# Laying out the maxima, the last body and the last remainder of an eight-core Macaron transformer block anew

## What was changed

- In the two bodies with 10 units, one unit goes behind the second scores and one behind the fourth product; two are left at the end of the body. Bodies with 8 units or fewer keep their order.
- The last body (cycle 29) and the two steps behind the loop become one hand-written sequence: the scores of the second last step come ahead of the remainder products of the steps before, and the block's remainder products and the output product of block 6 are moved.
- The last step's float32 exponential is taken in two halves, and its remainder by VectorE alone, in two halves. GpSimd no longer takes a share of it.
- For the last block, the output product goes ahead of the transposes of the sums, and the copy of the products is done in two halves.
- 13 dummy matmuls instead of 18 behind the last block, 3 instead of 4 behind the last transposes, and 3 new ones ahead of the last remainder products.
- In the second feed-forward part, the first hidden chunk multiplies the high part of its input before the low part is there.

```diff
 WARM_STEP = 2
-WARM_END = 18
-WARM_LAST = 4
+WARM_END = 13
+WARM_LAST = 3
+WARM_WAIT = 3
 SCORE_ROWS = DK + 2
...
 DOUBLE_CYCLES = range(1, SINGLE, 2)
+LAST_DOUBLE = DOUBLE_CYCLES[-1]
...
+UNIT_SLOTS = ("first scores", "second scores", "first product", "second product", "third scores", "third product",
+              "fourth scores", "fourth product", "remainders")
+def units_behind(cycle, what):
+    units = units_of_double(cycle)
+    room = {"second scores": len(units) > 8, "fourth product": len(units) > 9, "remainders": 2}
+    at = 0
+    for slot in UNIT_SLOTS:
+        n = int(room.get(slot, 1))
+        if slot == what:
+            return units[at:at + n]
+        at += n
+def maxima_behind(cycle, *slots):
+    return [("max", unit) for what in slots for unit in units_behind(cycle, what)]
 def jobs_of(cycle):
-    units = [("max", unit) for unit in units_of_double(cycle)]
-    return (shifts_due(cycle) + units[:1] + sums_due(cycle) + units[1:6] + products_due(cycle) + units[6:])
-JOBS = [job for cycle in DOUBLE_CYCLES for job in jobs_of(cycle)] + [("sums", BLOCKS - 1), ("out", BLOCKS - 1)]
+    return (shifts_due(cycle) + maxima_behind(cycle, UNIT_SLOTS[0]) + sums_due(cycle)
+            + maxima_behind(cycle, *UNIT_SLOTS[1:8]) + products_due(cycle) + maxima_behind(cycle, UNIT_SLOTS[8]))
+JOBS = [job for cycle in DOUBLE_CYCLES for job in jobs_of(cycle)] + [("out", BLOCKS - 1), ("sums", BLOCKS - 1)]
 JOB_INDEX = {job: n for n, job in enumerate(JOBS)}
...
-            for t in range(EARLY, STEPS):
+            for t in range(EARLY, STEPS - 1):
                 remainder(t)
...
                         act.wait_ge(lo_share_ready, SHARED.index(t - 2) + 1)
+                if t == STEPS - 1:
+                    for k in range(KPS):
+                        nc.scalar.activation(Pf[:, t % 2, QB * k:QB * (k + 1)], scores[:, k, :],
+                                             ACT.Exp).then_inc(exp_done, 1)
+                    return
                 nc.scalar.activation(Pf[:, t % 2, :].rearrange("p (k q) -> p k q", k=KPS), scores,
...
                 act.wait_ge(product_done, SPB * (g + 1))
+                if g == BLOCKS - 1:
+                    for a in range(2):
+                        own = slice(OWN * a, OWN * (a + 1))
+                        nc.scalar.copy(U[:, own], UB[:, own]).then_inc(u_copied, 1)
+                    return
                 nc.scalar.copy(U, UB).then_inc(u_copied, 1)
...
+            def row_sums(full):
+                link(nc.vector.reduce_sum(qsum[:, :], full.rearrange(
+                    "p (t i o) -> p t i o", t=TPB, o=32)[:, :, 0:2, 0], AXX))
+                return nc.vector.reciprocal(rsum[:, :], qsum[:, :])
+            def add_products(full):
+                for a in range(2):
+                    for u in range(OWN_TILES):
+                        q = OWN_TILES * a + u
+                        last = nc.vector.scalar_tensor_tensor(
+                            X[:, u, :], full[:, P * q:P * (q + 1)], rsum[:, q:q + 1], X[:, u, :],
+                            ALU.mult, ALU.add)
+                    if a == 0:
+                        link(last)
+                return last
+            def last_remainder():
+                t = STEPS - 1
+                dve.wait_ge(product_done, t + 1 - RING)
+                for k in range(KPS):
+                    part = slice(QB * k, QB * (k + 1))
+                    dve.wait_ge(exp_done, t + 1 + k)
+                    nc.vector.tensor_tensor(Pl[:, t % RING, part], Pf[:, t % 2, part], Ph[:, t % RING, part],
+                                            ALU.subtract).then_inc(lo_share_ready, 1)
             def job(kind, n):
...
                 elif kind == "sums":
-                    link(nc.vector.reduce_sum(qsum[:, :], full.rearrange(
-                        "p (t i o) -> p t i o", t=TPB, o=32)[:, :, 0:2, 0], AXX))
-                    last = nc.vector.reciprocal(rsum[:, :], qsum[:, :])
+                    last = row_sums(full)
                 elif kind == "out":
...
                         dve.wait_ge(x_biased, OWN_TILES)
-                    for a in range(2):
-                        for u in range(OWN_TILES):
-                            q = OWN_TILES * a + u
-                            last = nc.vector.scalar_tensor_tensor(
-                                X[:, u, :], full[:, P * q:P * (q + 1)], rsum[:, q:q + 1], X[:, u, :],
-                                ALU.mult, ALU.add)
-                        if a == 0:
-                            link(last)
+                    last = add_products(full)
                 last.then_inc(job_free, 1)
...
             for cycle in DOUBLE_CYCLES:
-                units = units_of_double(cycle)
                 for due in shifts_due(cycle):
                     job(*due)
-                for unit in units[:1]:
+                for _, unit in maxima_behind(cycle, UNIT_SLOTS[0]):
                     unit_job(unit)
...
                     job(*due)
-                for unit in units[1:6]:
+                for _, unit in maxima_behind(cycle, *UNIT_SLOTS[1:8]):
                     unit_job(unit)
...
                 share(2 * cycle + 1)
+                if cycle == LAST_DOUBLE:
+                    share(2 * cycle + 2)
+                    share(2 * cycle + 3)
                 for due in products_due(cycle):
                     job(*due)
-                share(2 * cycle + 2)
+                if cycle < LAST_DOUBLE:
+                    share(2 * cycle + 2)
                 if block_ends(cycle + 1):
                     copy_sums((cycle + 1) // CPB - 1)
-                for unit in units[6:]:
+                for _, unit in maxima_behind(cycle, UNIT_SLOTS[8]):
                     unit_job(unit)
-                share(2 * cycle + 3)
+                if cycle < LAST_DOUBLE:
+                    share(2 * cycle + 3)
             share(STEPS - 2)
-            share(STEPS - 1)
+            last_remainder()
             copy_sums(BLOCKS - 1)
-            job("sums", BLOCKS - 1)
-            job("out", BLOCKS - 1)
+            dve.wait_ge(job_full, len(JOBS))
+            row_sums(job_banks[JOB_INDEX["sums", BLOCKS - 1] % 2]).then_inc(job_free, 1)
+            dve.wait_ge(job_free, len(JOBS) - 1)
+            add_products(job_banks[JOB_INDEX["out", BLOCKS - 1] % 2]).then_inc(job_free, 1)
             for what, i in AFTER:
...
                 gate, _, up = hidden_banks(k, n)
+                if k == len(HIDDEN_STEPS) - HC:
+                    wait_hi(pe, "T2", 0)
+                    for full, w in ((gate, 0), (up, 1)):
+                        nc.tensor.matmul(full, w_t[:, w, P * c:P * (c + 1)], XT[:, columns], start=True, stop=False)
+                    wait_emptied(pe, "T2", 0)
+                    for full, w, done in ((gate, 0, gate_full), (up, 1, up_full)):
+                        nc.tensor.matmul(full, w_t[:, w, P * c:P * (c + 1)], XTL[:, columns], start=False, stop=True
+                                         ).then_inc(done, 1)
+                    return
                 for full, w, done, emptied in ((gate, 0, gate_full, silu_ready), (up, 1, up_full, h_ready)):
...
                     b, c = divmod(i, HC)
-                    wait_emptied(pe, "T" + what[1], b)
+                    if (what, i) != ("H2", 0):
+                        wait_emptied(pe, "T" + what[1], b)
                     hidden(HIDDEN_STEPS.index((what, i)), c, columns_of(what, b))
...
                     for q in range(TPB):
+                        if n == BLOCKS - 1 and q == OWN_TILES:
+                            pe.wait_ge(u_copied, n + 2)
                         head = 2 * n + q // OWN_TILES
...
                     pe.wait_ge(const_ready, 6)
-                pe.wait_ge(lo_ready, s + 1)
-                if s in SHARED:
-                    pe.wait_ge(lo_share_ready, SHARED.index(s) + 1)
+                if s < STEPS - 1:
+                    pe.wait_ge(lo_ready, s + 1)
+                    if s in SHARED:
+                        pe.wait_ge(lo_share_ready, SHARED.index(s) + 1)
                 if js == 0 and s >= SPB:
...
                     first, final = js == 0 and k == 0, js == SPB - 1 and k == KPS - 1
+                    if s == STEPS - 1:
+                        pe.wait_ge(lo_share_ready, len(SHARED) + k)
                     hi, lo = (part[:, s % RING, QB * k:QB * (k + 1)] for part in (Ph, Pl))
...
                 around(what, i)
-            for cycle in DOUBLE_CYCLES:
-                units, t, s = units_of_double(cycle), 2 * cycle, 2 * cycle - 2
+            def find_maxima(cycle, slot):
+                for due in maxima_behind(cycle, slot):
+                    job(*due)
+            for cycle in DOUBLE_CYCLES[:-1]:
+                t, s = 2 * cycle, 2 * cycle - 2
                 scores(t)
...
                     job(*due)
-                for unit in units[:1]:
-                    job("max", unit)
+                find_maxima(cycle, "first scores")
                 scores(t + 1)
...
```

(48 more changed lines are left out.)

## What the kernel has to compute

```python
def _L0_ffn_ref(x, w_gate, w_up, w_down):       # integer weights times 1/127
    h = jax.nn.silu(x @ wg.T) * (x @ wu.T)      # 128 -> 384
    return h @ wd.T                             # 384 -> 128

def _L0_attn_ref(z, ...):                       # 16 heads of 64
    q = z @ wq @ fcq_w + fcq_b                  # k and v alike
    ...
    scores = jnp.einsum('bihd,bjhd->bhij', q, k) / scale
    attn = jax.nn.softmax(scores, axis=-1)
    out = jnp.einsum('bhij,bjhd->bihd', attn, v)
    return out.reshape(b, n, N_HEAD * D_V) @ fco_w + fco_b

x = L0_attn_z                                   # 1 x 2048 x 128, float32
x = x + 0.5 * _L0_ffn_ref(_layernorm(x), ...)
x = x + _L0_attn_ref(_layernorm(x), ...)
x = x + 0.5 * _L0_ffn_ref(_layernorm(x), ...)
```

## Where the time went without the edit

| what | before |
|---|---|
| median of three runs | 246.08 us (245.81 to 246.26) |
| the profiled execution's own time | 246.11 us |
| its span on the slowest core (core 7) | 244.3 us |
| span of the other seven cores | 242.0 to 242.7 us |
| TensorE clock granted, mean of the span | 0.993 on core 7, 0.998 to 1.0 on the others |
| PE busy (matmuls) | 232.6 us, 95% |
| ACT busy | 175.8 us, 72% |
| POOL busy | 164.3 us, 67% |
| DVE busy | 159.0 us, 65% |
| chain that ended last | PE 84%, DVE 9%, issue 2%, ACT 2% |

### Profiler output for the unedited kernel

One profiled execution on the slowest core, in us unless ns is written; L12 is line 12 of the kernel. 1 busy time (PEld: TensorE's weight loads), 2 busy tenths in 40 slices (PEclk: granted clock), 3 DMA queues, 4 the chain that ended last, 5 costly groups with the idle time before them and its releaser, 6 DMA issues.

```text
span 244.3 us, 4403 instructions; the slowest of 8 cores (242.0 to 244.3 us)
## 1 busy us (share of the span) xinstructions
PE 232.6 (95%) x1579; PEld 154.1 (63%) x1579; DVE 159.0 (65%) x381; ACT 175.8 (72%) x250; POOL 164.3 (67%) x129
## 2 busy tenths in 40 slices
PE   7899999999898989999999999999999999999695
PEld 7879878677564646655665665666565566455294
DVE  1598867998786467665756765767676565355342
ACT  3388988877983758497767949768794886996511
POOL 6426843909797675877959769795895975864510
PEclk9999999999999799999999999999999999999999
DMA  5960001232100000000000000000000000000000
GB/s 135 220 152 4 1 3 43 62 81 56 24 0 0 1 3 0 0 3 1 0 3 0 0 4 1 0 0 3 0 3 1 0 0 3 1 3 3 0 3 23
DMA packets 6926, 5.11 MB, mean 21 GB/s; under 512 B 1127, under 2 KB 6456, under 8 KB 6904
## 3 DMA queue, kind: packets, MB, share of 16 engines
q1 hardware_dynamic: 5960, 4.24, 7.7%
q10 hardware_dynamic: 944, 0.59, 0.9%
HBM read 3.09 MB, written 0.13 MB: 13 GB/s over the span
## 4 chain that ended last, share of the span: by engine, by line
PE 84%; DVE 9%; issue 2%; ACT 2%; POOL 1%; DMA 1%; POOLq 0%; DVEq 0%; ACTq 0%
PE banks L956 14%; PE banks L1177 10%; PE banks L1198 10%; PE banks L1131 10%; PE banks L1132 10%; DVE pm L770 5%; PE banks L948 5%; PE banks L1208 5%; PE banks L1019 3%; PE banks L937 3%; PE banks L1161 3%; PE banks L1043 2%; PE banks L1055 2%; PE banks L1071 1%; DVE Pl L874 1%
## 5 line engine op out<-in xcount | busy, mean ns | idle before, releaser
L496 POOL TENSOR_TENSOR Pl<-work,Ph 128x1024 f16<-128x1024 f32 (+1 forms) x64 | 125.3, 1981 | 37.9 <-ACT work L657 37.9
L770 DVE TENSOR_REDUCE pm<-banks 128x1 f32<-128x512 f32 x128 | 85.6, 688 | 29.3 <-PE banks L956 28.8
L652 ACT ACTIVATE Ph<-banks 128x1024 f16<-128x1024 f32 x64 | 65.8, 1028 | 37.1 <-PE banks L1132 37.0
L657 ACT ACTIVATE work<-banks 128x1024 f32<-128x1024 f32 x64 | 65.9, 1030 | 0.0
L956 PE MATMUL banks<-KK,QQ 128*128 128x512 f32 x128 | 59.3, 490 | 3.4 <-DVE pm L770 2.8
L1131 PE MATMUL banks<-QQ,KK 128*128 128x512 f32 x128 | 52.3, 409 | 1.2 <-DVE QL L837 0.5
L1132 PE MATMUL banks<-QL,K 66*128 66x512 f32 x128 | 51.1, 399 | 0.0
L1177 PE MATMUL banks<-Ph,TT 128*128 128x512 f16 x128 | 38.7, 388 | 0.5 <-ACT work L657 0.5
L956 PEld LDWEIGHTS banks<-KK,QQ 128*128 128x128 f32 x128 | 23.1, 190 | 23.1 <-DVE pm L770 10.2
L1198 PE MATMUL banks<-Pl,TT 128*32 128x512 f16 x256 | 30.8, 381 | 0.6 <-POOL Pl L496 0.6
L1201 PE MATMUL banks<-Pl,ones 128*32 128x512 f16 x128 | 30.8, 381 | 0.0
(11 more groups left out here) (134 smaller groups left out, 289.8 us busy)
## 6 DMA issues: line engine op xcount, KB each, us to landing
X<-in_z SPq DMA_DIRECT2D x4, 256.0 KB, 7.0
QQ<-QQ SPq DMA_DIRECT2D x16, 64.0 KB, 2.0
fo_u<-in_fco_w SPq DMA_DIRECT2D x1, 512.0 KB
K<-KK SPq DMA_DIRECT2D x4, 128.0 KB, 2.3
fq<-in_fcq_w SPq DMA_DIRECT2D x1, 256.0 KB, 4.6
fk<-in_fck_w SPq DMA_DIRECT2D x1, 256.0 KB, 5.3
fv<-in_fcv_w SPq DMA_DIRECT2D x1, 256.0 KB, 6.1
w_int<-in_w_gate ACTq DMA_DIRECT2D x1, 192.0 KB, 4.6
```

Of the source, the lines that this page charges most:

```text
L496: nc.gpsimd.tensor_tensor(Pl[:, t % RING, part], Pf[:, t % 2, part], Ph[:, t % RING, part], ALU.subtract).then_inc(lo_ready, 1)
L652: nc.scalar.activation(Ph[:, t % RING, :].rearrange("p (k q) -> p k q", k=KPS), scores, ACT.Exp)
L657: nc.scalar.activation(Pf[:, t % 2, :].rearrange("p (k q) -> p k q", k=KPS), scores, ACT.Exp).then_inc(exp_done, 1)
L770: return nc.vector.reduce_max(pm[:, block_ % 2, tile, chunk:chunk + 1], full, AXX)
```

## On the chip

Run time went down by 0.98%.

The changed kernel takes 243.66 us (median of four executions, 243.59 to 243.86) against 246.17 us: the ratio is 0.9902, with a 95% interval of 0.9885 to 0.9919. So it is 2.5 us faster, about half of the 5.2 us that were forecast, and 0.06 us above the upper end of the range.

The account below looks back on a forecast made before the run. The prediction took TensorE to bound the kernel, with waits at the places that change. Its terms, 1.5 + 0.8 + 1.2 + 1.5 + 0.2 = 5.2 us off 246.17 us, gave 240.9 us, between 239.0 and 243.6 us.

Parts of the forecast that it names:

- the clock: Behind the first body's stall on core 7: without the stall the fall of the granted clock goes too; 1.2 us counted.
- the last steps: Last steps: scores of the second last step come earlier, so ScalarE's idle 1.95 us goes; 1.5 us counted.
- The first body: End of first 10-unit body: two units fewer save 1.99 us, two matmuls of 0.24 us reappear; 1.5 us net.
- the forecast's own argument for the other side: Bodies and last feed-forward part: VectorE lacks room, stalls only move, idle TensorE's clock falls; about 248 us; slower 0.04.
- The second body: End of the second 10-unit body: the pair of maxima at 89.59 us (1.30 us) goes likewise; about 0.8 us net.
- The output product ahead of the sums' transposes: Last block: about nothing, since the sums' reduction now follows the output product.
- Fewer dummy matmuls behind the last block: Behind the last block: the passes filled TensorE until the transposes, so fewer only leave it idle; no gain counted.
- The split first chunk of the second feed-forward part: Second feed-forward part, first hidden chunk: splitting it gives about 0.2 us.

## Review

### Why the prediction was wrong

The direction was right, but 5.2 us were forecast and 2.5 us measured. Two of the five terms failed, the clock (1.2 us forecast, nothing measured) and the last steps (1.5 us forecast, 0.2 us measured). The two body terms came to nearly the forecast sum by luck, since one was too large and the other too small. The main cause of the gain is the spread of the maxima in the two bodies with 10 units. With that part alone the kernel took 243.85 us against 246.09, and undisturbed cores, those with a mean granted clock above 0.993, were 2.0 us shorter; the rest of the change by itself, chiefly the new end, shortened them by 0.3 us. Its time by itself was 244.25 us, 1.8 us less than before, but that is the clock of the slowest core: seven of its ten executions had no disturbed core, against 4 of 27 before.

- **The first body, 1.5 us forecast; 0.8 us.** The forecast took two of the four maxima off the end of the body (1.99 us) and put two matmuls of 0.24 us back. VectorE's time on the chain there fell by 1.73 us, from 3.29 to 1.56 us. What was put back was mis-sized: the body came to its end 0.95 us later. The unit behind the second scores goes into a bank that waits for maxima from ahead of the loop, so TensorE's first products started at 69.17 instead of 68.27 us. The place is not all of it: with that unit put behind the fourth product instead, TensorE waited 0.75 us for a maximum there, and undisturbed cores gained only 0.2 us. VectorE had little room in this part, as the forecast's own argument for the other side had it: it was busy for 6.05 of 6.30 us up to 68.7 us, and for all of the 1.70 us behind that (core 4).
- **The second body, 0.8 us forecast; 1.3 us.** The forecast took only the two maxima (1.30 us) off; VectorE's copy of the sums ahead of them (0.69 us) left the chain as well. Both bodies together made 2.1 us by the traces, against 2.3 us forecast.
- **The clock, 1.2 us forecast; nothing.** The step said: without the four maxima in a row, the slowest core's fall of the clock goes too. The profiled execution shows no fall at the old place, but one at a new place. Core 0 of the changed kernel ran at half clock from 68.7 to 72.1 us, from where a new second wait at the start of the first body ends, and each of four executions had one or two cores with a mean clock of 0.993, at 241.8 to 242.1 us, where the others had 239.0 to 240.5. With that one unit put behind the fourth product instead, the time was 242.10 us and no core of 24 fell; together with the removal of the new dummy matmuls it was 241.13 us and no core of 40 fell, against 6 of 48 with the dummy matmuls removed and the unit left in its place. So the place of this unit decides whether the clock falls there; that the second wait is how it does so rests on the trace, where the fall begins as that wait ends, and was not varied by itself. On cores with one and the same program the clock fell on some and not on others, 6 of 32 with the change. The Trainium skill, "TensorE: Matmul & The Clock Gate", Part 1, says that the array's activity is judged in windows that run free of the program, so that the same kernel meets them at another phase each time; these counts fit that.
- **The last steps, 1.5 us forecast; 0.2 us.** The step said: the scores of the second last step come earlier, ScalarE's wait of 1.95 us goes, and the end follows. The mechanism was there as far as ScalarE: the wait went, a wait of 0.63 us came two steps earlier, and ScalarE ended its last exponential 1.26 us earlier, counted from the scores of the last body. The step that failed is that the end would follow. TensorE had become the bound: VectorE had the last remainder at 224.50 us, TensorE ended the products before at about 224.7 us, and then ran the three new dummy matmuls for 0.86 us. The forecast did not price these at all; it spoke only of fewer dummy passes. Without them the kernel took 242.82 us, 0.84 us less, and the chain behind them was as long as with them. The rest of the 1.26 us, 0.17 us, went to TensorE's own work.
- **The output product ahead of the sums' transposes, about nothing forecast; about nothing.** From the copy of the products to the first add it is 2.49 us (226.22 to 228.71 us) instead of 2.40 (228.48 to 230.88).
- **Fewer dummy matmuls behind the last block, no cost forecast; none seen.** TensorE was idle for 1.31 us ahead of the last transposes (core 4), and the granted clock stayed at 1.00 from there to its last matmul.
- **The split first chunk of the second feed-forward part, 0.2 us forecast; 0.2 us.** From the start of the low part to the last sum it is 3.78 us (233.59 to 237.37) instead of 4.00 (235.75 to 239.75).

By the steps of two undisturbed cores the sum is 2.1 + 0.2 - 0.1 + 0.2 = 2.4 us. The spans of these two cores differ by 242.5 - 240.3 = 2.2 us, the mean spans of all undisturbed cores by 2.3 us, and the slowest core, disturbed in both kernels, shows 244.3 - 241.8 = 2.5 us.

### What to carry to other kernels

When work is moved out of a wait into a gap, look at what the new place itself waits for: here one matmul put behind the second scores added a second wait, up to 68.6 us, which took back about half of the first body's gain, and with it the fall of the slowest core's clock stayed in the kernel. Put later, it met another wait of 0.75 us and gained undisturbed cores only 0.2 us, but no core's clock fell. A wait that goes on one engine is worth no more than the slack that the next engine leaves, and dummy matmuls put into a wait must be checked again when the wait gets shorter: 0.86 us of them stood on the path. With a metric of the slowest core, compare undisturbed cores to see what the program does, and count how many cores are disturbed to see what the metric does.

### What was not expected of the hardware

The clock fell for 3.4 us on one of eight cores that ran the same program, at a place where no single wait of TensorE was longer than 0.84 us in that trace, and it cost that core about 1.9 us (241.8 against the undisturbed mean of 239.9). Where it falls depends on the kernel's order, and a fall late in the kernel cost less: with the new bodies and the old end, 1.1 to 1.6 us on five cores at about 228 us (241.3 to 241.8 us against 240.2) against 1.9 us on one core at 69 us (242.1 us). With the units put back and only the end new, three of ten executions had a disturbed core against 23 of 27 before. Those three cores had 243.9 to 244.1 us, about 2 us above the others, as with an early fall; before, 19 of 27 executions had a core at 243.9 us or more. So the late falls that the new end avoids do not explain it all: as far as the spans tell them apart, early falls came in fewer executions too. No trace shows where those three fell, and the cause stays open.
